# Attention of the fourth layer: 32x32 sub-tiles, head pairs packed into five key blocks, slope and mask added in PSUM

## The chip, the cores and the metric

The kernel runs on one core of a Trainium2 chip. The time is the device time of one execution in microseconds (us), as the median over several executions. Engines: PE is TensorE (PEld its weight loads), DVE VectorE, ACT ScalarE, POOL GpSimd, SP the engine that issues most transfers.

## The reference

The program is a decoder of four layers over x of shape (16, 128, 256), each with an attention, a cross attention and a feed-forward network, and a layer norm ahead of each. The change touches one of the twelve steps, the attention of the fourth layer:

```python
def _L3_attn_ref(x, Wq, Wk, Wv, Wo):          # x: 16 batches, 128 tokens, 256
    slopes = 0.5 ** (exponents * 8.0 / n_heads)            # 16 heads
    rel = pos[None, :] - pos[:, None]
    bias = slopes[:, None, None] * rel[None]
    causal = pos[None, :] <= pos[:, None]
    bias = jnp.where(causal[None], bias, -jnp.inf)
    ...
    scores = jnp.einsum('bhqd,bhkd->bhqk', q, k) / scale   # head size 16
    attn = jax.nn.softmax(scores + bias, axis=-1)
    out = jnp.einsum('bhqk,bhkd->bhqd', attn, v)
    return out.transpose(0, 2, 1, 3).reshape(Bsz, Tlen, H * D) @ Wo.T
x = x + _L3_attn_ref(_layernorm(x), ...)
```

Of the 128x128 scores of a head, the part above the diagonal has no weight. In blocks of 32x32 that leaves 10 of 16 blocks.

## The kernel before

x stays in SBUF as 16 tiles of 128 tokens x 256. The twelve steps run one after the other, each in a `Block` in which every engine has its own program; engines meet by semaphores (`Signal`). The weights of the next step are loaded by SP while a step runs.

The fourth layer's attention is `phase_attn3`, a call of `attn16`. It is a loop (`Fori`) over 4 groups of 4 batches, so that its instructions are written once and run four times. In a group PE first makes the projections of 512 tokens: keys, queries, and values with a column of ones behind each head (`vx`, 17 columns for a head). Keys are stored as `kTm`, eight copies of each half, each with all but one head set to zero, so that one matmul of 128 rows against 512 columns gives the scores of four heads. Then come 16 units u (batch t, four heads q), in a software pipeline over the engines:

- PE `scores` (L429): one matmul of 512 columns. DVE adds the table of slope and mask with a minus sign (L386) and takes the minimum (L388). ACT makes four exponentials of 128x128 (L354).
- PE turns the four probability blocks by matmul with the identity (L437), ACT copies them from PSUM (L342), and PE weighs the values, four matmuls of 17 columns (L448).
- After four units DVE divides by the sum (L393, L396), PE turns the output (L473), ACT copies it (L347), PE multiplies by Wo (L481) and DVE adds to x (L401).

The first layer's attention, `phase_attn0`, which the change leaves as it is, is built otherwise. It is written out for its 16 batches, without a loop. There a token sees only keys of its own block of 32, so that for each head and batch four blocks of 32x32 are wanted. Keys are stored as `km`, two copies (even and odd heads). PE puts a mask into four PSUM banks with `bf16` matmuls against the identity (L743), adds the scores with matmuls on 32x32 tiles of the array (L749, 32 of them for a batch), and weighs the values with matmuls on such tiles (L767, 64 for a batch). DVE takes maximum and difference for all 16 heads at once (L655, L656), ACT makes one exponential (L622), and DVE turns the probabilities in blocks of 32x32 (L663). The projections of the next group are cut in eight jobs (`Turns`, lines L711, L247 and L254), two in each batch, through two PSUM banks.

PE executes its program in order. A matmul of the source in fp32 stands in the trace as two MATMUL records and two weight loads, one in bf16 or a transpose as one of each.

## Time and profile before

| | us |
|---|---|
| median of 3 runs | 2903.48 |
| lowest and highest of them | 2896.97, 2911.37 |
| profiled execution, its own time | 2901.37 |
| span of its trace | 2899.6 |

The span runs from the first to the last instruction of the program. The attention of the fourth layer lies at 2068.9 to 2331.3 us of it, that of the first layer at 6.7 to 141.7 us. The columns of the views are explained with their rows below.

### The profile page before, as it was taken

To read this page: it belongs to the slowest core of one execution; us is meant where nothing else is said; L and a number is where in the kernel's file an instruction comes from. 1 tells how busy PE (TensorE), PEld (TensorE's weight loads), DVE (VectorE), ACT (ScalarE), POOL (GpSimd) and SP (SyncE) were. 2 spreads that over 40 slices of the span, in tenths; PEclk is the share of its full clock that TensorE was granted. 3 is DMA by queue.
4 is the path that set the end of the run, shared out by engine and by line. 5 is a ranking of instruction groups with operands and counts; after the bars stand their busy time and mean duration, and the time that the engine had idled before them with its cause. 6 is when DMAs were issued, how large, how long until landed. Compare 5 with 4: busy or idle time off the path is not lost. (4 is left out here: it accounts for less than half of the span.)

```text
span 2899.6 us, 47449 instructions
## 1 busy us (share of the span) xinstructions
PE 2420.5 (83%) x18302; PEld 1756.8 (61%) x18302; DVE 1596.6 (55%) x3037; ACT 1224.1 (42%) x2256; POOL 341.0 (12%) x315
## 2 busy tenths in 40 slices
PE   7878897899777788799889999939898865599997
PEld 5634446566543455456547667728666644599997
DVE  4423354656345556577645655565445533676764
ACT  3245503444354322455424323435456611366663
POOL 0000000000011000000020321100000000143442
PEclk9888857989888899799999999969989965699998
DMA  2010001000001000200010010000000011466664
GB/s 74 26 43 29 0 20 34 0 1 1 22 22 62 27 0 0 58 1 1 1 26 1 7 51 0 0 29 0 0 0 0 0 44 60 156 209 200 209 200 117
DMA packets 63117, 125.76 MB, mean 43 GB/s; under 512 B 16148, under 2 KB 45973, under 8 KB 62821
## 3 DMA queue, kind: packets, MB, share of 16 engines
q1 hardware_dynamic: 54150, 111.81, 11.6%
q0 software_dynamic: 8832, 12.06, 2.0%
q8 instruction: 95, 1.56, 0.2%
q14 instruction: 40, 0.33, 0.0%
HBM read 110.19 MB, written 15.76 MB: 43 GB/s over the span
## 5 line engine op out<-in xcount | busy, mean ns | idle before, releaser
L247 PE MATMUL ps<-all_xnT,all_w 128*128 128x512 f32 (+2 forms) x496 | 250.4, 645 | 10.0 <-DVEq L1831 5.3
L209 POOL TENSOR_TENSOR all_rstd<-all_mv,all_cst 128x4 f32<-128x4 f32 x56 | 11.2, 200 | 1721.0 <-DVE all_mv L192 1721.0
L3253 PE MATMUL ps<-ffn_xh,ffn_wh 128*128 128x256 f32 x644 | 184.7, 287 | 1.5 <-DVE ffn_xl L3430 1.5
L3253 PE MATMUL ps<-ffn_xh,ffn_wl 128*128 128x256 f32 x644 | 182.9, 284 | 0.0
L3253 PE MATMUL ps<-ffn_xl,ffn_wh 128*128 128x256 f32 x644 | 182.8, 284 | 0.0
L2664 ACT ACTIVATE xattn_sc<-xattn_sc,xattn_mx 128x128 f32<-128x128 f32 x256 | 81.8, 390 | 207.2 <-DVE xattn_mx L2716 207.0
L247 PEld LDWEIGHTS ps<-all_xnT,all_w 128*128 128x128 f32 (+2 forms) x496 | 93.2, 200 | 122.9 <-issue 109.5
L3425 DVE TENSOR_TENSOR ffn_wl<-ffn_fresh,ffn_wh 128x1792 fp32r<-128x1792 f32 x69 | 139.4, 2023 | 26.2 <-ACT ffn_wh L3303 26.2
L1848 DVE SCALAR_TENSOR_TENSOR attn_xc<-attn_cx,all_w,attn_xc 128x512 f32<-128x512 f32 (+1 forms) x144 | 107.4, 750 | 62.5 <-ACT attn_xc L1698 59.1
L254 PE MATMUL ps<-all_w,all_xnT 128*128 128x256 f32 (+3 forms) x384 | 114.5, 446 | 13.5 <-ACT ffn_vec L2389 8.6
L3253 PEld LDWEIGHTS ps<-ffn_xh,ffn_wh 128*128 128x128 f32 x644 | 124.2, 193 | 1.9 <-DVE ffn_xl L3430 1.9
L3253 PEld LDWEIGHTS ps<-ffn_xl,ffn_wh 128*128 128x128 f32 x644 | 124.1, 193 | 0.0
L3253 PEld LDWEIGHTS ps<-ffn_xh,ffn_wl 128*128 128x128 f32 x644 | 124.1, 193 | 0.0
L3303 ACT ACTIVATE ffn_wh<-ffn_fresh 128x1792 fp32r<-128x1792 f32 x69 | 117.0, 1696 | 13.8 <-DMA ffn_fresh<-in_l3f_w 13.8
L2763 PE MATMUL ps<-xattn_qcT,xattn_wq 96*128 96x512 f32 x256 | 110.9, 594 | 0.0
L199 DVE TENSOR_SCALAR all_xn<-all_x,all_mv,all_rstd 128x256 f32 (+1 forms) x224 | 85.8, 446 | 45.5 <-POOL all_rstd L211 45.4
L222 PE MATMUL ps<-all_cst,all_xn 128*128 128x128 f32 x312 | 53.0, 325 | 68.9 <-DVE all_xn L199 67.7
L354 ACT ACTIVATE attn_sc<-attn_sc,attn_mx 128x128 f32<-128x128 f32 x256 | 81.6, 390 | 64.2 <-DVE attn_mx L388 64.1
L2646 POOL TENSOR_TENSOR xattn_qk<-xattn_rot 128x512 f32<-128x512 f32 x68 | 86.2, 1268 | 190.8 <-DVE xattn_rot L2700 190.8
L3290 POOL DMA_INDIRECT x_acc<-ffn_y,ffn_row_i x46 | 79.0, 1717 | 217.0 <-ACT ffn_y L3331 208.4
L187 DVE BATCH_NORM_STATS2 all_bn<-all_x 128x6 f32 (+1 forms) x224 | 78.3, 411 | 44.4 <-DMA all_x<-x_seq 10.4
L254 PEld LDWEIGHTS ps<-all_w,all_xnT 128*128 128x128 f32 x384 | 68.8, 211 | 52.5 <-issue 30.5
(415 smaller groups left out, 6056.6 us busy)
## 6 DMA issues: line engine op xcount, KB each, us to landing
ffn_fresh<-in_l3f_w SPq DMA_DIRECT2D x69, 896.0 KB, 4.8
xattn_ctxT<-in_ctxT SPq DMA_DIRECT2D x17, 512.0 KB, 3.9
xattn_ctx<-in_ctx SPq DMA_DIRECT2D x9, 512.0 KB, 3.9
all_x<-in_x_rows SPq DMA_DIRECT2D x4, 512.0 KB, 7.1
all_x<-x_seq SPq DMA_DIRECT2D x4, 512.0 KB, 5.3
all_w<-in_l2x_o SPq DMA_DIRECT2D x1, 2048.0 KB, 9.2
all_w<-in_l2f_up SPq DMA_DIRECT2D x1, 2048.0 KB, 10.0
x_acc<-all_x SPq DMA_DIRECT2D x1, 2048.0 KB, 7.6
```

What stands on the lines that cost most here:

```text
L199: dve.tensor_scalar(k.xn[:, t, :], k.x[:, i * TG + t, :], k.mv[:, t, 0:1], k.rstd[:, t, 0:1], ALU.subtract, ALU.mult).then_inc(self.xn_rea ...
L247: last = pe.matmul(out, w[:, c, n0:n1], k.xnT[:, c, a:b], start=start and c == 0, stop=stop and c == KC - 1)
L254: last = pe.matmul(out, k.xnT[:, c, t * P:(t + 1) * P], w[:, c, n0:n1], start=c == 0, stop=c == KC - 1)
L354: last = act.activation(sc[:, u % nS, h], sc[:, u % nS, h], ACT.Exp, bias=mx[:, u % nS, h:h + 1], scale=-1.0)
L1848: ins = dve.scalar_tensor_tensor(out, cx[0:n, c % 2, :, j:j + P], tap, out, ALU.mult, ALU.add)
L2646: pool.tensor_tensor(qk[:, n, :], a[:, 0], a[:, 1], ALU.add).then_inc(qk_ready.sem, 1)
L2664: last = act.activation(sc[:, u % nS, h], sc[:, u % nS, h], ACT.Exp, bias=mx[:, u % nS, h:h + 1], scale=-1.0)
L2763: last = pe.matmul((R, S)[e][n % 2][:, :], w, src, start=True, stop=True)
L3253: last = pe.matmul(out, a, b, start=start and n == 0, stop=stop and n == 2)
L3290: pool.indirect_dma_start(acc[:, :], bass.IndirectOffsetOnAxis(ap=row_i[:, at:at + 1], axis=0), y[:, j % 2, v, :], None, compute_op=ALU.ad ...
L3303: act.activation(wh[:, j % 2, piece(q)], fresh[:, piece(q)], ACT.Copy).then_inc(high_ready.sem, 1)
L3425: dve.tensor_tensor(wl[:, j % 2, piece(q)], fresh[:, piece(q)], wh[:, j % 2, piece(q)].bitcast(F32), ALU.subtract).then_inc(low_ready.sem, 1)
```

## The change

`phase_attn3` no longer calls `attn16`, which is gone; it is written in the manner of `phase_attn0`.

- Two heads (2h and 2h+1) share five key blocks of 32. Query block j of the even head needs key blocks 0 to j. The scores of the odd head are written in reversed block order (query block n at the partitions of 3-n), so it needs 4-j blocks there. Together they always fill 5 of 5 blocks: a row of 8 pairs x 5 x 32 = 1280 scores for a batch, in four banks of 320.
- Mask and slope are put into PSUM by PE (L2964, L2965 of the new program), eight matmuls of 320 columns, bf16. The slope is in three bf16 parts, 12 rows. Queries and keys add to them by 64 matmuls on 32x32 tiles (L2976, 32 to 128 columns).
- DVE takes the maximum of each of 40 blocks, then by four small operations the maximum of each head, subtracts it (1280 elements), and turns the probabilities in 32x32 blocks (L2888). ACT makes one exponential of 1280 elements.
- The values are weighed by 160 matmuls on 32x32 tiles (L2997), 10 for a head. Since a tile needs its values at the partitions of its probabilities, SP copies the values of each group three times within SBUF, shifted by 32, 64 and 96 partitions: six transfers for a group (L2793). The first weighing of a group waits for them.
- The loop over groups is gone; the 16 batches are written out. The jobs of the next group go through a single PSUM bank. Keys are stored in two copies for each half and not in eight.
- The table of constants that is loaded at the start grows by 308 columns; the table of slope and mask (2048 columns) that was loaded with the weights of the step gives way to 12 rows of 1280.

```diff
@@ -98,16 +98,38 @@
+    quarter, place = p[:, None] // PAIR, np.arange(SPAN)[None, :] // PAIR
+    cols["mask_five"] = np.where(((place == quarter) | (place == FIVE - 1)) & (np.arange(SPAN)[None, :] % PAIR > p[:, None] % PAIR),
+                                 NEG, 0.0)
+    mine = np.stack([np.arange(FIVE)[None, :] <= quarter, np.arange(FIVE)[None, :] > quarter], 1)
+    cols["five_of"] = mine.reshape(P, 2 * FIVE).astype(np.float64)
+    cols["five_far"] = np.where(mine, 0.0, NEG).reshape(P, 2 * FIVE)
+    cols["group_rows"] = (p[:, None] % QUARTERS == p[None, :] // PAIR).astype(np.float64)
...
+def slope_rows():
+    slopes = 0.5 ** (np.arange(1, AH + 1, dtype=np.float32) * 8.0 / AH)
+    left = np.zeros((QUARTERS, 4, KC, SPAN), np.float32)
+    for j in range(QUARTERS):
+        for i in range(4):
+            for c in range(KC):
+                for n in range(FIVE):
+                    e = int(n > j)
+                    block, mine = (n, j) if e == 0 else (n - j - 1, QUARTERS - 1 - j)
+                    key = (block - mine) * PAIR + np.arange(PAIR)
+                    left[j, i, c, n * PAIR:(n + 1) * PAIR] = np.float32(slopes[8 * c + 2 * i + e]) * key.astype(np.float32)
+    rows = []
+    for _ in range(3):
+        part = (left.view(np.uint32) & np.uint32(0xFFFF0000)).view(np.float32)
+        rows.append(part)
+        left = left - part
+    return np.ascontiguousarray(np.concatenate(rows, 0).reshape(SLOPE_ROWS, 4 * KC * SPAN))
...
-        [(arena[:, 4096:4096 + AH * P], k.ins["alibi"])]
+        [(arena[0:SLOPE_ROWS, at:at + 4 * KC * SPAN], k.ins["slopes"])]
+
+
+FIVE = QUARTERS + 1
+SPAN = FIVE * PAIR
+SLOPE_ROWS = 3 * QUARTERS
...
-    attn16(k, attn16_weights(arena), own, after, lambda quad: bias[:, quad])
+    km = k.sb("km", [P, 2, KC, 2, T])
+    vx = k.sb("vx", [P, 2, QUARTERS, TG, AH, AD + 1])
+    mask = k.sb("mask", [P, KC * SPAN], BF16)
+    group_of = k.sb("group_of", [SLOPE_ROWS, P], BF16)
+    bias = k.sb("bias", [SLOPE_ROWS, 4, KC * SPAN], BF16)
+    sc = k.sb("sc", [P, 2, 4 * KC * SPAN])
+    SB = k.psum[0:4]
+    V, O = k.psum[5:7], k.psum[7]
...
+    FIRST = [(n, 0, u) for n in ("turn", "k", "q", "v") for u in range(2)]
+    order = list(FIRST)
+    for q in range(BATCH):
+        order += first_job(q) + second_job(q)
+
+    norm = Norm(k, (4, 4))
+    jobs = Turns(k, k.psum[4:5], order)
...
+            after(sp)
+            for g in range(GROUPS):
+                for u in range(2):
+                    jobs.wait_freed(sp, ("v", g, u))
+                if g >= 2:
+                    sp.wait_ge(*pv_psum(0, TG * (g - 1)))
+                for d in range(1, QUARTERS):
+                    cut = P - d * PAIR
+                    for dst, src in ((slice(0, cut), slice(d * PAIR, P)), (slice(cut, P), slice(0, d * PAIR))):
+                        sp.dma_start(vx[dst, g % 2, d], vx[src, g % 2, 0]).then_inc(moved[g % 2].sem, 16)
...
+            def keys(g, c):
+                key = ("k", g, c)
+                jobs.wait_full(act, key)
+                for e in range(2):
+                    last = act.activation(km[:, g % 2, c, e, :], jobs.bank(key)[:, :], ACT.Copy, scale=k.c["even16"][:, e:e + 1])
+                last.then_inc(jobs.freed(key), 1)
...
+            def exponentials(q):
+                act.wait_ge(*scores_ready(0, q + 1))
+                act.activation(sc[:, q % 2, :], sc[:, q % 2, :], ACT.Exp).then_inc(probs_ready.sem, 1)
...
+            def subtract_max(q):
+                dve.wait_ge(*scores_psum(0, q + 1))
+                s = k.ps[:, 0:4, 0:KC * SPAN].rearrange("p i (n m) -> p i n m", m=PAIR)
+                chain(dve.tensor_reduce(top[:, :, :], s, AX.X, ALU.max))
+                wide = [P, 4 * KC, 2, FIVE]
+                part = k.c["five_far"].rearrange("p (a n) -> p a n", a=2).unsqueeze(1).broadcast_to(wide)
+                mine = k.c["five_of"].rearrange("p (a n) -> p a n", a=2).unsqueeze(1).broadcast_to(wide)
+                chain(dve.tensor_tensor(top_of[:, :, :, :],
+                                        top[:, :, :].rearrange("p i (c n) -> p (i c) n", c=KC).unsqueeze(2).broadcast_to(wide),
+                                        part, ALU.add))
+                chain(dve.tensor_reduce(mx[:, :, :], top_of[:, :, :, :], AX.X, ALU.max))
+                chain(dve.tensor_tensor(top_of[:, :, :, :], mx[:, :, :].unsqueeze(3).broadcast_to(wide), mine, ALU.mult))
+                chain(dve.tensor_tensor(shift[:, :, :], top_of[:, :, 0, :], top_of[:, :, 1, :], ALU.add))
+                dve.tensor_tensor(sc[:, q % 2, :].rearrange("p (i n m) -> p i n m", i=4, m=PAIR), s,
+                                  shift[:, :, :].rearrange("p (i c) n -> p i (c n)", c=KC).unsqueeze(3)
+                                  .broadcast_to([P, 4, KC * FIVE, PAIR]), ALU.subtract).then_inc(scores_ready.sem, 1)
+
+            def turn_probs(q):
+                dve.wait_ge(*probs_ready(0, q + 1))
+                if q >= 2:
+                    dve.wait_ge(*pv_psum(0, q - 1))
+                dve.transpose(pT[:, q % 2, :], sc[:, q % 2, :]).then_inc(pT_ready.sem, 1)
...
+            norm.vector(dve, 0)
+            subtract_max(0)
+            norm.vector(dve, 1)
+            turn_probs(0)
+            for q in range(BATCH):
+                g, t = q // TG + 2, q % TG
+                if q + 1 < BATCH:
+                    subtract_max(q + 1)
+                if t == 1 and g <= last_group:
+                    norm.vector(dve, g)
+                if q + 1 < BATCH:
+                    turn_probs(q + 1)
+                divide(q)
+                if q >= 1:
+                    add(q - 1)
+            add(BATCH - 1)
...
+            def scores(q):
+                g, t = q // TG, q % TG
+                if q >= 1:
+                    pe.wait_ge(*scores_ready(0, q))
+                if t == 0:
+                    jobs.wait_freed(pe, ("q", g, 1))
+                for i in range(4):
+                    pe.matmul(SB[i][:, 0:KC * SPAN], k.identb[:, :], mask[:, :], start=True, stop=False, skip_group_check=True)
+                    pe.matmul(SB[i][:, 0:KC * SPAN], group_of[:, :], bias[:, i, :], start=False, stop=False,
+                              skip_group_check=True)
+                for c in range(KC):
+                    for e in range(2):
+                        for n in range(QUARTERS):
+                            at = slice(t * P + n * PAIR, t * P + (n + 1) * PAIR)
+                            to, first = (n, 0) if e == 0 else (QUARTERS - 1 - n, QUARTERS - n)
+                            keys_at = slice(t * P, t * P + (n + 1) * PAIR)
+                            out_at = c * SPAN + first * PAIR
+                            for i in range(4):
+                                rows_of = slice(i * PAIR, (i + 1) * PAIR)
+                                last = pe.matmul(SB[i][to * PAIR:(to + 1) * PAIR, out_at:out_at + (n + 1) * PAIR],
+                                                 qT[rows_of, g % 2, c, at], km[rows_of, g % 2, c, e, keys_at], start=False,
+                                                 stop=True, skip_group_check=True)
+                last.then_inc(scores_psum.sem, 1)
+
+            def weigh(q):
+                g, t = q // TG, q % TG
+                pe.wait_ge(*pT_ready(0, q + 1))
+                if q >= 1:
+                    pe.wait_ge(*o_ready(0, q))
+                if t == 0:
+                    jobs.wait_freed(pe, ("v", g, 0))
+                    jobs.wait_freed(pe, ("v", g, 1))
+                    pe.wait_ge(*moved[g % 2](0, 16 * 2 * (QUARTERS - 1) * (g // 2 + 1)))
+                for h in range(AH):
+                    c, i, e = h // 8, h // 2 % 4, h % 2
+                    for b in range(QUARTERS):
+                        for n in range(b, QUARTERS):
+                            j, place = (n, b) if e == 0 else (QUARTERS - 1 - n, QUARTERS - n + b)
+                            rows_of = slice(j * PAIR, (j + 1) * PAIR)
+                            at = (i * KC + c) * SPAN + place * PAIR
+                            last = pe.matmul(V[e][n * PAIR:(n + 1) * PAIR, h // 2 * (AD + 1):(h // 2 + 1) * (AD + 1)],
+                                             pT[rows_of, q % 2, at:at + PAIR], vx[rows_of, g % 2, (b - j) % QUARTERS, t, h, :],
+                                             start=b == 0, stop=b == n, skip_group_check=True)
+                last.then_inc(pv_psum.sem, 1)
...
+            for key in FIRST:
+                if key == ("k", 0, 0):
+                    pe.wait_ge(*own)
+                if key == ("v", 0, 0):
+                    pe.wait_ge(*mask_set(0, 1))
+                    scores(0)
+                JOBS[key[0]](*key[1:])
+            for q in range(BATCH):
+                if q + 1 < BATCH:
+                    scores(q + 1)
+                for key in first_job(q):
+                    JOBS[key[0]](*key[1:])
+                if q >= 1:
+                    turn_out(q - 1)
+                weigh(q)
+                for key in second_job(q):
+                    JOBS[key[0]](*key[1:])
+                if q >= 1:
+                    project_out(q - 1)
+            turn_out(BATCH - 1)
+            project_out(BATCH - 1)
```

PE, a steady stretch of the loop before: three units of four heads each (L437 turns probabilities, L429 makes scores, L448 weighs values).

```order
1120 L437 MATMUL ps<-all_cst,attn_sc 128x128 x4
1121 L429 MATMUL ps<-attn_kTm,attn_qT 128x512
1122 L448 MATMUL ps<-attn_vx,attn_pT 128x17 x4
1123 L433 REGISTER_ALU
1124 L437 MATMUL ps<-all_cst,attn_sc 128x128 x4
1125 L429 MATMUL ps<-attn_kTm,attn_qT 128x512
1126 L448 MATMUL ps<-attn_vx,attn_pT 128x17 x4
1127 L433 REGISTER_ALU
1128 L437 MATMUL ps<-all_cst,attn_sc 128x128 x4
```

PE, one batch of the new program, from the end of its scores to its end (L269 is the projection job, L3007 turns the output, L2997 weighs values, L3013 multiplies by Wo). Ahead of these rows stand eight of L2964 and L2965 and the first rows of L2976.

```order
1207 L2976 MATMUL ps<-attn_km,attn_qT 32x64 x4
1208 L2976 MATMUL ps<-attn_km,attn_qT 32x96 x4
1209 L2976 MATMUL ps<-attn_km,attn_qT 32x128 x4
1210 L2976 MATMUL ps<-attn_km,attn_qT 32x32 x4
1211 L2976 MATMUL ps<-attn_km,attn_qT 32x64 x4
1212 L2976 MATMUL ps<-attn_km,attn_qT 32x96 x4
1213 L2976 MATMUL ps<-attn_km,attn_qT 32x128 x4
1214 L269 MATMUL ps<-all_xnT,all_w 128x512 x2
1215 L3007 MATMUL ps<-all_cst,attn_o 128x128 x2
1216 L2997 MATMUL ps<-attn_vx,attn_pT 32x17 x160
1217 L269 MATMUL ps<-all_xnT,all_w 128x512 x2
1218 L3013 MATMUL ps<-all_w,attn_oT 128x256 x2
```

What was four units of 9 matmuls each, in a loop, with the projections in one piece ahead of them, is now one piece of 8 + 64 + 160 matmuls for a batch, with the projections between, and no instruction of it is run twice.

DVE, scores of units before (L386 adds the table, L388 takes the minimum; L53 and L382 are waits).

```order
1036 L386 SCALAR_TENSOR_TENSOR attn_sc<-ps,all_w 128x512
1037 L53 ISA
1038 L388 TENSOR_REDUCE attn_mx<-attn_sc 128x4
1039 L382 REGISTER_ALU
1040 L386 SCALAR_TENSOR_TENSOR attn_sc<-ps,all_w 128x512
1041 L53 REGISTER_ALU
1042 L388 TENSOR_REDUCE attn_mx<-attn_sc 128x4
```

DVE, one batch of the new program (L209 to L221 are the norm of a later group, which stands in one batch of four, in two groups).

```order
1052 L2870 TENSOR_REDUCE attn_top<-ps 128x40
1053 L2874 TENSOR_TENSOR attn_top_of<-attn_top,all_cst 128x80
1054 L2877 TENSOR_REDUCE attn_mx<-attn_top_of 128x16
1055 L2878 TENSOR_TENSOR attn_top_of<-attn_mx,all_cst 128x80
1056 L2879 TENSOR_TENSOR attn_shift<-attn_top_of 128x40
1057 L2880 TENSOR_TENSOR attn_sc<-ps,attn_shift 128x1280
1058 L209 BN_STATS all_bn<-all_x 128x6 x4
1059 L212 MEMSET all_spare 128x1
1060 L214 BN_AGGR all_mv<-all_bn 128x2 x4
1061 L221 TENSOR_SCALAR all_xn<-all_x,all_mv,all_rstd 128x256 x4
1062 L2888 STREAM_TRANSPOSE attn_pT<-attn_sc 128x1280
1063 L2893 RECIPROCAL attn_rden<-ps 128x16
```

Four pairs of DVE operations of 512 elements become six operations and a transpose, for a whole batch.

## Rows read from the trace of the kernel before

**Rows 1.** The page, part 1: engine, busy us, share of the span, instructions.
```profile
PE 2420.5 (83%) x18302; PEld 1756.8 (61%) x18302; DVE 1596.6 (55%) x3037; ACT 1224.1 (42%) x2256; POOL 341.0 (12%) x315
```

**Rows 2.** Stretches: length, busy PE, PEld, DVE, ACT, POOL, granted clock, DMA.
```profile
2068.90:2088.00 19.10, 14.56 (x40) 8.59 (x41) 8.52 (x21) 8.89 (x14) 1.42 (x3) 0.73 0.00 0
2088.00:2331.30 243.30, 212.32 (x1122) 154.97 (x1120) 130.63 (x252) 145.72 (x384) 4.84 (x8) 0.94 0.00 0
38.80:124.00 85.20, 77.45 (x2634) 56.46 (x2632) 42.82 (x96) 27.88 (x54) 2.41 (x4) 1.00 0.07 22
```

**Rows 3.** Groups, 2060 to 2350 us, by shape: busy us, mean ns, idle before.
```profile
L354 ACT ACTIVATE attn_sc<-attn_sc,attn_mx 128x128 f32<-128x128 f32 x256 | 81.6, 390 | 64.2 <-DVE attn_mx L388 64.1
L429 PE MATMUL ps<-attn_kTm,attn_qT 128*128 128x512 f32 x128 | 69.7, 633 | 0.0
L448 PE MATMUL ps<-attn_vx,attn_pT 128*128 128x17 f32 x512 | 66.0, 263 | 0.0
```

**Rows 4.** Timeline, PE in the first layer's attention: start, us, engine, line, count.
```profile
71.64 0.39 PE L743 MATMUL ps<-attn_mask,all_identb 128*128 128x128 bf16 x4
71.96 0.85 PE L749 MATMUL ps<-attn_km,attn_qT 32*32 32x64 f32 x64
72.74 1.98 PE L247 MATMUL ps<-all_xnT,all_w 128*128 128x512 f32 x4
...
74.88 1.26 PE L767 MATMUL ps<-attn_vx,attn_pT 32*32 32x17 f32 x128
```

**Rows 5.** Groups of the first layer's attention, 0 to 140 us, by shape.
```profile
L663 DVE STREAM_TRANSPOSE attn_pT<-attn_sc 128x512 f32<-128x512 f32 x16 | 11.4, 710 | 16.4 <-ACT attn_sc L622 16.4
...
L655 DVE TENSOR_REDUCE attn_mx<-ps 128x16 f32<-128x512 f32 x16 | 11.0, 689 | 23.1 <-PE ps L749 23.1
...
L622 ACT ACTIVATE attn_sc<-attn_sc 128x512 f32<-128x512 f32 x16 | 10.0, 626 | 15.4 <-DVE attn_sc L656 15.4
```

**Rows 6.** Timeline, PE: a weighing of 128 records that is broken off.
```profile
87.86 1.25 PE L767 MATMUL ps<-attn_vx,attn_pT 32*32 32x17 f32 x127
91.23 0.20 PE L767 MATMUL ps<-attn_vx,attn_pT 32*32 32x17 f32 x1 [2.12 <-issue]
```

**Rows 7.** Stretches between such breaks; columns as in rows 2.
```profile
35.58:61.62 26.04, 25.02 (x762) 17.32 (x763) 14.11 (x34) 8.79 (x17) 1.21 (x2) 0.94 0.02 4
69.49:91.23 21.74, 19.62 (x636) 14.37 (x636) 10.99 (x23) 6.74 (x13) 0.00 (x0) 1.00 0.02 4
91.23:124.15 32.92, 29.06 (x1017) 21.34 (x1018) 15.54 (x30) 9.69 (x19) 0.00 (x0) 1.00 0.11 36
```

**Rows 8.** DMA queues in those three stretches, the same order: packets, MB, share.
```profile
q8 instruction: 6, 0.10, 1.7%
...
q8 instruction: 5, 0.08, 1.6%
...
q8 instruction: 8, 0.13, 1.5%
```

**Rows 9.** Four stretches that end with a break; columns as in rows 2.
```profile
58.28:61.62 3.34, 2.33 (x155) 1.95 (x143) 2.03 (x4) 1.50 (x3) 0.00 (x0) 1.00 0.02 5
66.71:69.49 2.78, 1.88 (x130) 1.45 (x130) 1.33 (x9) 1.94 (x4) 1.21 (x2) 1.00 0.03 6
87.56:91.23 3.67, 1.55 (x131) 1.28 (x130) 1.70 (x3) 1.50 (x3) 0.00 (x0) 1.00 0.02 4
119.76:124.15 4.39, 1.80 (x136) 1.44 (x132) 2.09 (x3) 0.90 (x2) 0.00 (x0) 1.00 0.37 122
```

**Rows 10.** Stretches of one product with Wo (L782 alone): length, PE, PEld, clock, DMA.
```profile
113.60:114.70 1.10, 1.03 (x4) 0.58 (x4) 1.00 0.00 0
135.30:137.40 2.10, 2.07 (x4) 1.17 (x4) 0.50 0.00 0
```

**Rows 11.** DMA issues: KB each, us to landing.
```profile
all_x<-x_seq SPq DMA_DIRECT2D x4, 512.0 KB, 5.3
x_acc<-all_x SPq DMA_DIRECT2D x1, 2048.0 KB, 7.6
```

354 lines of the change are left out of this document (148 added, 206 removed).

## The prediction, made before the changed kernel ran

> **What bounds the kernel now.** I read the page first. PE is busy 83% of the span, far ahead of DVE and ACT [rows 1], but that is an average over twelve steps, so the stretches come next. The step that changes takes 19.1 us up to its first scores and 243.3 us from there: 262.4 us, 9% of the time [rows 2]. In the 243.3 us PE is busy for 212 at a granted clock of 0.94; DVE and ACT are at 131 and 146. PE sets the pace, with short waits for DVE and ACT inside each unit of four heads. That is 243.3 / 16 = 15.2 us for a batch. Where it goes is in the groups: the scores of 512 columns, three of four multiplied by zeros (69.7 us), the values with 128 rows for 17 columns (66.0), and on ACT 256 small exponentials (81.6) [rows 3].
>
> The first layer's attention is built as the new one will be, and gives prices for its parts. It runs at 7.1 us for a batch in steady state: 85.2 us hold 12 batches, PE busy for 77 of them [rows 2].
>
> **Step 1, the work itself.** A batch has now on PE: (a) eight matmuls of 320 bf16 columns. Four of 128 took 0.39 us [rows 4], so 8 x 2.5 / 4 times that is 1.95 us as an upper bound; the row holds a tail of about 0.15, so 1.3 is taken. (b) 64 score matmuls where the row has 32 in 0.85 us [rows 4]: 1.7 us by count, 2.1 by columns (80 on average for 64); 1.8 taken. (c) 160 weighing matmuls where the row has 64 (128 records) in 1.26 us [rows 4]: 3.1 us; the four matmuls in a row that add up in one tile could make it 4.5. 3.0 taken, since the tail comes once. (d) Two projection jobs of 1.8 (1.98 with the tail) [rows 4] in three batches of four, the product with Wo, 1.0 [rows 10], and its turn, 0.3 taken (two matmuls of 128 columns where four took 0.39). Sum 11.0 us, 8.4 in the batches whose jobs only turn x, 7.4 in the last group, which has no jobs. DVE: three passes of 1280 elements at 2.5 x 0.69 to 0.71 [rows 5] = 5.2 us, the wait for the exponential (2.5 x 0.63 = 1.6) [rows 5], and four new operations of 16 to 80 elements and three unchanged ones of at most 256, each below the 0.69 of 512 elements: 0.3 taken, 2.1 in all (4.8 at most). 8.9 us, and a norm in two batches. DVE runs beside PE and is the bound only in the last group. ACT has 1.6 + 0.4 + at most 2.5 of copies: no bound. Against 15.2 us the work alone would gain 4 to 5 us for a batch.
>
> **Step 2, feeding PE.** This is where I leave the sum of work. The weighing that starts at 87.86 us runs for 127 of its 128 records and then PE stands still for 2.12 us before the last one, with "issue" as reason: no semaphore was waited for [rows 6]. I looked for more such breaks, and counted what PE ran between them. From break to break it is 762 + 763 records, then 636 + 636, then 1017 + 1018 [rows 7]; with some waits for semaphores, which are instructions too but no records, that is 1536, 1280 and 2048, or 6, 5 and 8 times 256. And in the same stretches the queue that brings instructions moved exactly 6, 5 and 8 packets [rows 8], of 16 KB each. So PE's program comes in blocks of 256 instructions, one at a time, and PE stands at a block's end when the next has not come. How long a block takes to come is seen where PE ran out: the four stretches of one block that end with a break last 3.34, 2.78, 3.67 and 4.39 us (their counts hold records in flight at the edges) [rows 9], 3.5 on average. In the first layer's attention this hurts little: a batch has some 430 instructions, 1.7 blocks or 5.9 us of fetching for 7.1 us of work, and only a block that falls wholly on a burst of small matmuls comes late.
>
> In the new step a batch has 8 + 2 x 64 + 2 x 160 = 456 matmul records and as many weight loads, 912, and some 40 more for the rest: 950 instructions, 3.7 blocks. At 3.5 us that is 13.1 us for a batch, above the 11.0 of work. The loop before did not pay this: it ran some 2240 records in 243 us. The 640 instructions of a weighing are 2.5 blocks, which PE executes in 3 us and which come in 8. The blocks with the projection jobs last longer than their fetch: end of the weighing, second job, product with Wo, masks and half of the scores is 1.8 + 0.95 + 1.3 + 0.9 = 4.9 us, 1.4 over. So 14.0 to 14.5 us for a batch at the full clock.
>
> The Trainium skill, page "Runtime: NRT & Kernel Launch", section "Instruction fetch mechanics", also tells of 16 KiB blocks of 256 instructions, of which the next is fetched while one runs, and says that this is mostly hidden, as engines dispatch more slowly than the blocks come. For the blocks the trace agrees (6, 5 and 8 of 256); for "hidden" it does not where PE runs 128 small matmuls in 1.3 us. By the page the new step would cost its work alone, which is the first rival.
>
> **Step 3, the clock.** Where PE idles, its clock goes down. After the 4.39 us in which it was busy for 1.80, still at a granted 1.00 [rows 9], the granted clock falls, and a product with Wo takes 2.07 us at 0.50 (1.2 GHz) for 1.03 at 1.00 (2.4 GHz) [rows 10]. In a weighing that is fed block by block PE would be busy some 1.2 us of each 3.5, in all 16 batches. Jobs, masks, scores and products would then run at 1.2 GHz for a part of the time. Fully at 1.2 GHz these 7 to 8 us double, about half of that hidden under the fetching: +4; I take a bit less than half the time, +1.4. So 15.6 us for a batch (bounds 14.0 and 18.0): a little more than the 15.2 of before.
>
> **Step 4, start, boundaries and end.** Start: the projections go through one bank, so that PE waits for ACT's copy between jobs, 0.63 us for 512 elements [rows 5] and twice that for keys, with the waits 0.8 to 1.5 us six times, against some records at the low clock before: 24 us for 19.1 (20 to 28). First weighing: two value jobs and their copies (6 to 9 us with the scores ahead), then six transfers of 1.67 MB in all, issued by SP one after the other, each at least half a microsecond, while nothing else is on SP's queue. 512 KB took 5.3 us and 2048 KB 7.6 [rows 11], so 8 us: 18 us from the first scores to the first weighing (14 to 22). Behind that wait on PE stand all later instructions; DVE and ACT finish two batches' scores meanwhile and wait for it. At the three later group starts the same 8 us of transfer lie beside product, scores and a turn job (about 5 us, more when fed slowly): 0 to 4 us each, inside the bounds above. Then 15 batches at 15.6 = 234 us, the last weighing 8, and turn, copy, product, addition 4.
>
> Sum: 24 + 18 + 234 + 8 + 4 = 288 us for 262.4, +26. The larger table of constants at the start (158 KB more) and the transfer of the table of slope and mask that is gone (1 MB, under the feed-forward before) lie beside other work: 0, up to +0.5 us if the first norm had to wait. The profiled execution took 2901.37 us, 2.1 below the median of 2903.48, so +26 gives 2927 and 2929 by the median.
>
> **The rivals.** (1) Feeding is no limit, blocks come ahead when wanted. Then 11.0, 8.4 and in the last group DVE's 9 us, with waits at the group starts and some low clock: 11.5 on average x 15 = 172, + 20 + 18 + 3 + 4 = 217, 45 less: 2858. For it: the breaks are few: three of the four ends of rows 9 close the stretches in which rows 8 count 19 blocks, and the page's rule. Against it: the breaks sit on multiples of 256 with no exception, and none of the blocks there came in under 2.78 us. 17%. (2) Feeding limits, but a block comes in 3.0 us when PE runs dry at once, and the clock mostly stays: 3.7 x 3.0 = 11.1, 1.5 for the long blocks, 1.0 for the clock and waits: 13.6 x 15 = 204, + 22 + 18 + 7 + 4 = 255 to 262: 2896 to 2903. The 2.78 of rows 9 speaks for it. 20%. (3) The forecast, 50%: 2929 (2915 to 2944). (4) Worse: the pace of the slowest row, 4.39 us with transfers under way, or the low clock throughout: 17.6 x 15 = 264, + 28 + 20 + 9 + 4 = 325 less some overlap, 2955 to 2965. 13%. Slower than before begins where a batch takes more than 14.9 us, since start and first weighing cost some 15 us more than before; without step 2 no single price here reaches that. That the packing does not leave out work is excluded by the rows of the new order: 160 and 64 matmuls, 1280 elements.
>
> **How the numbers follow.** A difference of under 0.5% (14.5 us) can't be told from none here. Rival 1 and the lower edge of rival 2 are faster by more: 19%. Most of rival 2 and the lower edge of the forecast are within: 18%. The rest, 63%, is slower. The range leaves out the better half of rival 1 and the worse half of rival 4, 15% or so: 2864 to 2956.
>
> **What would show it.** On PE: idle time before L2997 and L2976 put down to "issue" of the order of 40 to 60 us, breaks every 256 instructions, some 60 instruction packets in the step, 13 to 16 us from one scores to the next, and a granted clock of 0.6 to 0.85 for 0.94. DVE's passes near 1.5 to 1.7 us; PE's weighing of 320 records spread over 5 to 8 us. I am wrong if that weighing takes 3 to 3.5 us in one piece; then the step lasts about 220 us. I am wrong in step 3 if the granted clock stays above 0.9, and in step 4 if PE waits more than 4 us for the shifted values at the later groups.

## The result, and the profile after

The changed kernel takes 2955.4 us (median of 4 runs, 2954.5 to 2959.4), the kernel before, measured beside it, 2902.5 (2897.0 to 2911.4). The ratio is 1.0162, 95% interval 1.0135 to 1.0189: slower by 1.6%. The profiled execution has a span of 2952.7 us where the one of before had 2899.6, 53.1 more. All of it lies in the changed step: its last addition ends at 2384.10 us, where it ended at 2331.21 before, +52.9.

Stretches of the kernel after (length, busy PE, PEld, DVE, ACT, POOL, granted clock, DMA), up to the first scores and from there, to be held against rows 2:

```profile
2068.90:2092.00 23.10, 13.61 (x36) 5.35 (x37) 3.16 (x13) 6.84 (x12) 1.53 (x4) 0.85 0.00 0
2092.00:2384.90 292.90, 223.77 (x7521) 159.03 (x7520) 113.10 (x199) 45.69 (x65) 3.62 (x6) 0.71 0.10 26
```

ACT went from 146 to 46 us and DVE from 131 to 113, as the change means them to. PE is busy for 224 us, 11 more than before; it runs almost seven times as many matmul records; and its clock is granted at 0.71 where it was 0.94. It also stands idle for 69 us, 31 before. What it waits for stands in the waits of PE in the step (line, what for, us in total, times, longest):

```profile
PE ps L2997 <- issue: 46.5, 26, 2.5
PE ps L2997 <- DMA attn_vx<-attn_vx: 19.0, 4, 5.4
PE ps L2932 <- DVE all_xn L221: 5.1, 1, 5.1
PE ps L269 <- ACT attn_km L2822: 2.7, 2, 1.4
```

L2997 is the weighing. 46.5 us of its idle time, in 26 stops, wait for no semaphore. The DMA queues of the step, first before (2069 to 2331 us), then after (2069 to 2385), show what came meanwhile, packets and MB:

```profile
q8 instruction: 2, 0.03, 0.1%
```

```profile
q8 instruction: 59, 0.97, 1.3%
```

And the timeline of PE shows how it looks in one batch, the first of the third group (start, us, line, count, idle before):

```profile
2245.65 1.78 PE L2976 MATMUL ps<-attn_km,attn_qT 32*32 32x32 f32 x128
2247.36 0.66 PE L2932 MATMUL ps<-all_cst,all_xn 128*128 128x128 f32 x4
2247.86 0.38 PE L3007 MATMUL ps<-all_cst,attn_o 128*128 128x128 f32 x2
2252.95 2.76 PE L2997 MATMUL ps<-attn_vx,attn_pT 32*32 32x17 f32 x189 [4.71 <-DMA attn_vx<-attn_vx]
2257.58 1.98 PE L2997 MATMUL ps<-attn_vx,attn_pT 32*32 32x17 f32 x128 [1.87 <-issue]
2261.32 0.34 PE L2997 MATMUL ps<-attn_vx,attn_pT 32*32 32x17 f32 x3 [1.76 <-issue]
```

A piece that lies between two such stops is always 128 records, which with their 128 loads are 256 instructions. A first piece can be longer (189 here, 255 at 2160.64 us): the end of a block has gone by in it without a stop, so the next block was there already. Three whole pieces as stretches, each from its first record to the next piece:

```profile
2111.28:2115.03 3.75, 2.00 (x128) 1.89 (x128) 0.00 (x0) 0.00 (x0) 0.00 (x0) 0.50 0.02 4
2257.58:2261.32 3.74, 1.98 (x128) 1.87 (x128) 0.00 (x0) 0.00 (x0) 0.00 (x0) 0.50 0.02 4
2372.95:2376.42 3.47, 1.96 (x128) 1.85 (x128) 0.00 (x0) 0.00 (x0) 0.00 (x0) 0.50 0.02 5
```

I count ten whole pieces in the step up to 2384 us: seven are followed by the next after 3.74 to 3.76 us, two after 3.47, and one after 4.01 (2184.05 to 2188.06 us). So where PE has run dry a block of 256 comes every 3.5 to 4.0 us, mostly 3.74; PE works it off in 2.0 at half clock, and the rest is idle. The 59 packets made PE stop 26 times, all in the weighings; elsewhere the next block came in time. That is a correlation still. The experiments ask whether the coming of the blocks is the cause, what the waits for the shifted values and the masks cost, and what part the clock has.

### The profile page after: what moved, and what is told of

Read it like the earlier page. It is cut to its first block and busy times, and to the rows that moved or that the text cites. A ratio compares the mean times of both kernels' runs of the same rounds, so it can differ in the third digit from the quotient of the medians.

```text
span 2952.7 us, 59349 instructions
## 1 busy us (share of the span) xinstructions
PE 2430.2 (82%) x24694; PEld 1762.2 (60%) x24694; DVE 1574.1 (53%) x2976; ACT 1122.3 (38%) x1935; POOL 341.0 (12%) x314
## 5 line engine op out<-in xcount | busy, mean ns | idle before, releaser
L269 PE MATMUL ps<-all_xnT,all_w 128*128 128x512 f32 (+2 forms) x496 | 259.8, 660 | 10.4 <-DVEq L1637 5.3
L269 PEld LDWEIGHTS ps<-all_xnT,all_w 128*128 128x128 f32 (+2 forms) x496 | 93.6, 203 | 121.7 <-issue 102.6
L2997 PE MATMUL ps<-attn_vx,attn_pT 32*32 32x17 f32 x5120 | 71.7, 200 | 65.5 <-issue 46.5
L221 DVE TENSOR_SCALAR all_xn<-all_x,all_mv,all_rstd 128x256 f32 (+1 forms) x220 | 84.6, 448 | 49.7 <-POOL all_rstd L233 49.6
L2997 PEld LDWEIGHTS ps<-attn_vx,attn_pT 32*32 32x32 f32 x5120 | 67.4, 126 | 71.5 <-issue 71.4
L209 DVE BATCH_NORM_STATS2 all_bn<-all_x 128x6 f32 (+1 forms) x220 | 76.9, 412 | 44.9 <-DMA all_x<-x_seq 10.2
```

Source lines behind the costliest of these rows:

```text
L221: dve.tensor_scalar(k.xn[:, t, :], k.x[:, i * TG + t, :], k.mv[:, t, 0:1], k.rstd[:, t, 0:1], ALU.subtract, ALU.mult).then_inc(self.xn_rea ...
L269: last = pe.matmul(out, w[:, c, n0:n1], k.xnT[:, c, a:b], start=start and c == 0, stop=stop and c == KC - 1)
L2997: last = pe.matmul(V[e][n * PAIR:(n + 1) * PAIR, h // 2 * (AD + 1):(h // 2 + 1) * (AD + 1)], pT[rows_of, q % 2, at:at + PAIR], vx[rows_of, ...
```

## The experiments

The expectations name theories by letters. F: PE is held up by the arrival of its instructions. A: the array and its clock set the pace, and the stops are only a symptom. W: the waits for the shifted values and for other engines set the end. M and S are about the masks, C about the clock; they are told where they are used.

Unless said otherwise an edit is one to the changed kernel. The kernel before, timed beside each, had medians from 2901.6 to 2912.7 us, so ratios to it are compared. "Phase" is the changed step in the profiled execution, from the start of the last addition of the step ahead (2067.82 us, both before and after) to the end of its own last addition. It is one execution of each kernel, and for e_quarter_loop it is the slowest of ten (2928.6 us).

| kernel | median us | ratio to before (95%) | phase us |
|---|---|---|---|
| before | 2902.5 | 1 | 263.4 |
| after | 2955.4 | 1.0162 (1.0135 to 1.0189) | 316.3 |
| e_quarter_loop | 2915.9 | 1.0007 (0.9988 to 1.0025) | 279.9 |
| e_quarter_unrolled | 2954.5 | 1.0171 (1.0131 to 1.0210) | 316.3 |
| e_one_group_unrolled | 2923.6 | 1.0066 (1.0044 to 1.0088) | 283.3 |
| e_one_group_loop | 2932.7 | 1.0095 (1.0064 to 1.0126) | 295.9 |
| e_bf16_weigh | 2864.5 | 0.9853 (0.9811 to 0.9895) | 223.2 |
| e_wide_values | 2951.7 | 1.0155 (1.0112 to 1.0198) | 310.9 |
| e_values_first | 2961.1 | 1.0165 (1.0134 to 1.0195) | 314.9 |
| e_masks_grouped | 2952.6 | 1.0137 (1.0106 to 1.0167) | 309.9 |
| e_filled_end | 2963.0 | 1.0198 (1.0167 to 1.0229) | 326.6 |
| e_before_unrolled | 2929.1 | 1.0075 (1.0046 to 1.0105) | 294.2 |
| e_bf16_all_moves | 2853.8 | 0.9792 (0.9758 to 0.9826) | 209.6 |
| e_bf16_masks | 2833.4 | 0.9759 (0.9729 to 0.9788) | 196.2 |

**A small loop in the place of written-out instructions (e_quarter_loop, e_quarter_unrolled).** This pair settles the main question. The same products in the same order with the same addresses, once from a loop and once written out. Both run heads 0 to 3 four times and leave out the products of heads 4 to 15, so they are probes and no kernels for use:

```diff
-                for h in range(AH):
...
+                heads = range(4) if q else range(AH)
+                with pe.Fori(0, 4 if q else 1):
+                    for h in heads:
+                        ...
```

and for its partner

```diff
+                for _ in range(4 if q else 1):
+                    for h in heads:
+                        ...
```

> In the weighing of batches 1 to 15 the products of heads 0 to 3 (160 PE instructions) are run four times by a small loop, in the place of those of all 16 heads written out (640); heads 4 to 15 keep their result of batch 0, so the output is not the reference's. The number of products and loads that PE runs, their shapes, the other engines' work and every wait are those of the changed kernel. Theory F (PE is held up by the arrival of its instructions): a body of 160 instructions lies in one or two blocks of 256 that are still there at the next pass; only some 480 instructions per batch then have to come, 1.9 blocks, and the 46.5 us of issue idle in the weighing shrink to under 15; with less idle PE's clock is granted more of the time. The kernel gets 45 to 90 us shorter than the changed one's 2955. Theory F with a store that keeps nothing (each pass brought in anew): as now, or longer by about 2 us for each jump, 60 jumps, 0 to 120 us longer. Theory A (the array itself, with 32x32 tiles in the same banks, sets the pace, the breaks being its symptom): within 5 us of the changed kernel.

> The partner of the run with the small loop: in the weighing of batches 1 to 15 the products of heads 0 to 3 stand four times in the program, written out, the same 640 PE instructions with the same addresses in the same order as the loop ran them (heads 4 to 15 keep their result of batch 0, so the output is not the reference's). Theory F: as the changed kernel, 2950 to 2960 us, 46 us of issue idle in the weighing, breaks after each 128 records, 59 instruction packets. Rival: the gain of the loop came from its addresses (the same three heads' places four times over, in the banks and in SBUF), not from its instructions: as with the loop, 2910 to 2920.

Measured: written out, time and phase are the changed kernel's. The loop is 48 us faster by the ratios (0.0164 of 2906; their intervals leave some 12 us either way), 39 by the medians, and its phase is 36.4 shorter. The text had 45 to 90 against the changed kernel, so the gain is at or below its lower edge. The weighing's groups (busy us and mean ns, idle before), loop first:

```profile
L2999 PE MATMUL ps<-attn_vx,attn_pT 32*32 32x17 f32 x5120 | 77.0, 198 | 25.7 <-DMA attn_vx<-attn_vx 20.1 <-issue 4.0
```

```profile
L2999 PE MATMUL ps<-attn_vx,attn_pT 32*32 32x17 f32 x5120 | 72.6, 200 | 64.7 <-issue 44.9 <-DMA attn_vx<-attn_vx 19.7
```

The issue idle goes from 44.9 to 4.0 us, the instruction packets from 59 to 31, and the timeline of the loop has the 320 records in one piece:

```profile
2213.90 4.42 PE L2999 MATMUL ps<-attn_vx,attn_pT 32*32 32x17 f32 x320
2218.25 3.60 PE L269 MATMUL ps<-all_xnT,all_w 128*128 128x512 f32 x4
```

With the executed products, addresses and waits equal, only the way in which PE gets its instructions differs. Theory F is shown, theory A and the rival of the addresses fall. Of the 52.9 us that the step had grown, 36.4 go with the loop, and 16.5 stay with 4.0 us of issue idle left. That is by an execution that took 12.7 us more than the loop's median; by its ratio the kernel with the loop is level with the one before. The phase gained 36.4 us where 40.9 of idle went: a weighing in one piece takes 4.2 to 4.75 us at full clock, where 2.65 us held 255 records of the changed kernel. That the clock went up with it, as the text had it, holds only a little: 0.74 from the first scores on, for 0.71.

**A large loop (e_one_group_unrolled, e_one_group_loop).** The jobs of groups 1 to 3 are left out; batches 3 to 14 are written out or run as six passes over two batches:

```diff
...
+        def spread(eng, step):
+            ...
+            with eng.Fori(0, (BATCH - 4) // 2) as i:
+                for q in (3, 4):
+                    step(q, i)
```

> One half of a pair. In the fourth layer's attention the turns and projections of groups 1 to 3 are left out and all 16 batches take their queries, keys and values from group 0 (query rows of batch 0 or 1), so the output is not the reference's; every batch is still written out one after the other. Against the changed kernel this leaves out 12 jobs' groups of PE, ACT and Pool work (3.6 us of PE per batch in the sum) and the later shifting transfers. Theory F (PE is held up by the arrival of its instructions): about 710 to 750 PE instructions per batch are left, 2.9 blocks of 256; at the 3.74 us that a block of 128 products took from start to start in the changed kernel that is 10.8 us, so some 11 to 13 us per batch where the changed kernel has 17.9, the weighing still broken off after each 128 records with 1.5 to 2.5 us of issue behind it, and instruction packets of the phase near 46. Theory A (the array and its clock set the pace, the breaks are only a symptom): about 9 to 12 us per batch. This run alone decides nothing; it is the base of the next.

> The other half: the same work as the run written out (the same part left out), but batches 3 to 14 run as six passes of a loop over two batches, some 1,450 PE instructions in its body, instead of being written out. The executed products, loads, transfers and waits are the same. Theory F: if the body stays where it was once brought in, its passes after the first need no new instructions; the issue idle inside the weighing goes, and the phase gets 12 x 2 to 4 us = 25 to 50 us shorter than written out, with a higher granted clock. If the body does not stay, the breaks are still there and the two runs are alike (theory F then predicts the same spacing, and the packets would show a new fetch in each pass). Theory A: within 5 us of the written-out run, for the array does the same.

The count of instructions in these two texts is wrong. A batch without jobs still has 462 matmul records and as many loads, so 924 instructions and the waits, not 710 to 750, and the loop's body some 1,860. At 3.74 us for 256 that is 13.6 us a batch. Measured written out: 15.5 us from one weighing to the next (2107.71 to 2324.83 us for 14), where the changed kernel has 17.5. The jobs' 3.6 us of PE work a batch left, their instructions are few, and only 2.0 us came back. A rival for that is the clock: without the jobs it is granted at 0.57 from the first scores on, where the changed kernel has 0.71, so what was left ran slower. The run doesn't part the two.

The loop was slower yet, its phase by 12.6 us and its median by 9 (the intervals of the two ratios overlap). Its timeline at two passes, 34 us apart:

```profile
2183.10 2.81 PE L3003 MATMUL ps<-attn_vx,attn_pT 32*32 32x17 f32 x160
2187.28 1.95 PE L3003 MATMUL ps<-attn_vx,attn_pT 32*32 32x17 f32 x128 [1.38 <-issue]
2191.03 0.77 PE L3003 MATMUL ps<-attn_vx,attn_pT 32*32 32x17 f32 x32 [1.79 <-issue]
...
2210.74 0.44 PE L2969 MATMUL ps<-attn_mask,all_identb 128*128 128x320 bf16 x1 [2.00 <-issue]
...
2217.00 2.53 PE L3003 MATMUL ps<-attn_vx,attn_pT 32*32 32x17 f32 x160
2221.18 1.95 PE L3003 MATMUL ps<-attn_vx,attn_pT 32*32 32x17 f32 x128 [1.65 <-issue]
2224.65 0.77 PE L3003 MATMUL ps<-attn_vx,attn_pT 32*32 32x17 f32 x32 [1.52 <-issue]
```

The breaks stand at the same products in each pass (after record 160 and 288 of one weighing, 208 of the other; two later passes add one 128 records earlier), while written out they wander from batch to batch (131, 128, 61, then 180, 128, 12). The phase has 67 instruction packets, 58 written out. So the blocks are counted from the jump's target, every pass brings the body anew, and each of the five jumps back costs up to 2.0 us of its own; the waits of PE give them in all:

```profile
PE ps L3003 <- issue: 46.7, 30, 2.6
PE ps L2969 <- issue: 9.1, 5, 2.0
```

The outcome is the second case of the text: the body does not stay. The Trainium skill, page "Runtime: NRT & Kernel Launch", section "Instruction fetch mechanics", says that a taken branch to a page outside the present window stops the engine until that page has come, and the trace agrees (9.1 us in five jumps). The same section gives PE room for 2,048 instructions and calls that room a first-in, first-out store. Here a body of some 1,860 was brought anew each time, so room of that size did not keep it.

**Half the instructions (e_bf16_weigh).**

```diff
-    vx = k.sb("vx", [P, 2, QUARTERS, TG, AH, AD + 1])
+    vx = k.sb("vx", [P, 2, QUARTERS, TG, AH, AD + 1], BF16)
...
-    pT = k.sb("pT", [P, 2, 4 * KC * SPAN])
+    pT = k.sb("pT", [P, 2, 4 * KC * SPAN], BF16)
...
```

> Exponentials, turned probabilities and values in BF16 for the weighing alone (lower precision, nothing left out). A product of FP32 stands in the program of PE as two pairs of load and product, one of BF16 as one pair, so 320 of some 950 PE instructions per batch go: 2.5 blocks per batch for 3.7. Theory F: at 3.74 us a block 9.2 us, which is under the 11 us of work in the sum, so a batch takes 11 to 14 us for 17.9 and the kernel gets 60 to 110 us shorter. Theory A: the weighing's busy time halves (2.9 us per batch at the two clock levels mixed gives 1.5 to 3 us back), so 25 to 45 us shorter. Theory W (waits for the shifted values and for other engines set the end): under 20 us.

Measured: 91 us under the changed kernel and 93 in the phase, inside theory F's 60 to 110. The weighing's group:

```profile
L2998 PE MATMUL ps<-attn_vx,attn_pT 32*32 32x17 bf16 x2560 | 25.2, 173 | 20.5 <-issue 10.8 <-DMA attn_vx<-attn_vx 9.6
```

Issue idle fell by 35.7 us and the weighing's busy time by 46.5. Theory A's 25 to 45 is exceeded, but the second number alone comes to that, so the run parts the two less well than the loop does; the waits for values halved too (9.6 us for 19.0). It shows what is to be had.

**Twice the columns (e_wide_values).**

```diff
-                             pT[rows_of, q % 2, at:at + PAIR], vx[rows_of, g % 2, (b - j) % QUARTERS, t, h, :],
+                             pT[rows_of, q % 2, at:at + PAIR], vx[rows_of, g % 2, (b - j) % QUARTERS, t, h - e:h - e + 2, :],
...
```

> The weighing's products are 34 columns wide for 17 (a neighbouring head's values beside the head's own, written to places nobody reads), with the same number of PE instructions and the same result. Theory F: the columns lie under the wait for instructions; the phase moves by less than 6 us either way (a block's 128 products take some 0.2 to 0.6 us longer and then wait that much less). Theory A (streaming sets the pace): 320 records of 17 further columns are 5,440 columns, 2.3 us at full clock and 4.5 at half per batch, so 20 to 45 us longer.

Measured: no different in time, the phase 5.4 us shorter. They add only 3 us of busy time over 5,120 records (71.7 and 74.8 us), and the granted clock from the first scores on is 0.76 where it was 0.71, so part of their price may be paid by the clock. Theory A's 20 to 45 us for the columns is excluded. That the waiting for instructions is what hides them is not shown, since they cost next to nothing in busy time either.

**The shifted values (e_values_first).** Turns, then values, then keys and queries:

```diff
-        return [[("turn", g, 0)], [("k", g, 0)], [("q", g, 0)], [("v", g, 0)]][t] if g <= last_group else []
+        return [[("turn", g, 0)], [("v", g, 0)], [("k", g, 0), ("k", g, 1)], []][t] if g <= last_group else []
...
```

> The projection of a group's values is put ahead of that of its keys and queries, nothing is left out, so that the six transfers that shift the values start about a batch earlier. The weighing of batches 0, 4, 8 and 12 waits 5.4, 3.9, 4.7 and 4.9 us for them in the changed kernel, 19.0 in all. Theory W: those waits go or fall under 1 us each for groups 1 to 3 (the first one partly), 12 to 16 us shorter. Theory F: part of what is taken away returns as issue idle, since PE's next block comes only so fast: 5 to 12 us shorter. Rival: the clock is what was lost, not the wait: 0 to 5 us.

Measured: nothing gained, the phase 1.4 us shorter. The waits of PE show that the transfers' 19.0 us are gone and what took their place:

```profile
PE ps L2997 <- issue: 48.2, 31, 2.5
PE ps L269 <- ACT attn_km L2822: 6.8, 5, 1.4
...
PE ps L2964 <- DVE attn_sc L2880: 4.2, 1, 4.2
PE ps L269 <- ACT attn_qT L2828: 2.7, 4, 0.7
```

Two jobs in a row through the one bank wait for ACT's copies, the first scores' subtraction is now late, and issue idle rose by 1.7; with 0.7 for a copy of the values that is 12.7 us of the 19.0. All four jobs of keys and queries now stand in one batch, and the last batch of a group has none. Theory W's 12 to 16 us is not met, nor is theory F's 5 to 12; the 1.4 us lie in the range of the third case, but its reason, the clock, is not borne out (0.72 from the first scores on, for 0.71). The edit put other waits in the place of those that it took away, so it doesn't tell what the waits for the values cost by themselves.

**Masks and slopes (e_masks_grouped).**

```diff
                 for i in range(4):
                     pe.matmul(SB[i][:, 0:KC * SPAN], k.identb[:, :], mask[:, :], start=True, stop=False, skip_group_check=True)
+                for i in range(4):
                     pe.matmul(SB[i][:, 0:KC * SPAN], group_of[:, :], bias[:, i, :], start=False, stop=False,
                               skip_group_check=True)
```

> The four mask products of a batch (128 rows of the array) and its four slope products (12 rows) are issued in two groups of four, not alternating; nothing is left out. In the changed kernel the eight follow each other at 0.24 us at full clock and 0.375 at half, 1.9 and 3.0 us a batch. Theory M (each change between a product of 128 rows and one of 12 empties the array): the eight take 0.5 to 0.8 us less per batch at full clock, 8 to 14 us in all, less what comes back as issue idle, so 3 to 11 us shorter. Theory S (the 320 columns are all: 320 columns at 2.4 GHz would be 0.133 us, at 1.2 GHz 0.267, and the rest of the spacing is a fixed cost of each product): spacing unchanged, under 2 us either way.

Measured: the phase 6.4 us shorter, the ratio by 0.25%. The timeline, grouped, at half and at full clock:

```profile
2189.89 1.27 PE L2964 MATMUL ps<-attn_mask,all_identb 128*128 128x320 bf16 x4
2191.10 1.24 PE L2966 MATMUL ps<-attn_bias,attn_group_of 12*128 12x320 bf16 x4
...
2207.56 0.71 PE L2964 MATMUL ps<-attn_mask,all_identb 128*128 128x320 bf16 x4
2208.20 0.71 PE L2966 MATMUL ps<-attn_bias,attn_group_of 12*128 12x320 bf16 x4
```

From start to start it is 0.16 us a product (0.64 for four) at full clock, 0.30 at half. In the changed kernel they alternate and stand 0.24 and 0.375 apart:

```profile
2244.93 0.30 PE L2965 MATMUL ps<-attn_bias,attn_group_of 12*128 12x320 bf16 x1
2245.17 0.31 PE L2964 MATMUL ps<-attn_mask,all_identb 128*128 128x320 bf16 x1
2245.41 0.30 PE L2965 MATMUL ps<-attn_bias,attn_group_of 12*128 12x320 bf16 x1
```

So each change between a product of 128 and one of 12 rows costs 0.08 us: 0.64 us a batch, some 10 in all, of which 6 arrived in the phase; the 0.25% alone lies within the two intervals. Theory M is borne out in size. The PSUM bank isn't the reason: a mask product and the slope product behind it go to one bank, the next mask product to another, and both stand 0.24 us behind their neighbour. But the weights change together with the rows, and the run doesn't part these two. The Trainium skill, page "TensorEngine Tiling (Array Packing)", section "Key Properties", says that a change of the tiling mode, not merely of the tile, drains the array. The trace agrees in so far as the spacing shrinks by 0.08 us where neighbours have the same number of rows; whether 12 rows are another mode than 128 the page doesn't say.

**The clock (e_filled_end).** Two projections of no use in each of the last four batches, which have no jobs:

```diff
+                if q >= BATCH - TG:
+                    project(pe, k, k.psum[4][:, :], wk, 0, P)
...
```

> In batches 12 to 15 of the changed kernel, which have no projection jobs of a next group, two projections are run again at the places where the jobs of earlier batches stand, their result unused: eight in all, 1.98 us each at full clock and 3.78 at half, so 15.8 to 30 us of further PE work; nothing is left out. In the changed kernel the granted clock is 0.50 from 2337 us to the end of the phase at 2384. Theory C (wide products are what brings the clock back, and the low clock costs as much as the work): the clock of batches 13 to 15 is 1.00 for half of the time or more, masks, scores and the product with Wo take 4.3 us a batch for 8.5, and the 16 us of added work cost 0 to 10 us. Rival: the clock does not follow from them, or it isn't what the batches wait for: 15 to 30 us slower.

The stretch from 2337 us to the end, changed kernel first:

```profile
2337.00:2384.00 47.00, 35.69 (x1255) 25.46 (x1254) 14.50 (x25) 3.85 (x6) 0.00 (x0) 0.54 0.01 3
```

```profile
2337.00:2392.00 55.00, 44.17 (x1286) 27.84 (x1284) 14.99 (x25) 3.85 (x6) 0.00 (x0) 0.79 0.01 3
```

The clock rose from 0.54 to 0.79. The eight added projections took 1.9 to 3.8 us each, 23 in all, and the phase got 10.3 us longer; the kernel did by 10 by its ratio and by 8 by its median, which the intervals don't set apart from none. So over half of the added work was paid back, by the clock or by hiding under the fetches. Theory C's 0 to 10 us is met at its edge, and the rival's 15 to 30 is not. It is no gain, but it says that the low clock is a cost of its own. In the changed kernel it did come back once in this stretch without wide jobs, for some 3 us (0.67 from 2340 to 2350 us), and is 0.50 from 2350 us on; with them it is 0.66 to 0.99 in each 10 us of batches 13 to 15.

**The loop of the kernel before, written out (e_before_unrolled).** The edit is to the kernel before, on the four engines of `attn16`:

```diff
-            with pe.Fori(0, GROUPS) as i:
+            for i in range(GROUPS):
```

> The kernel before, with the loop over four groups in its first layer's attention written out on all engines; executed work the same, nothing left out. There PE's blocks of 256 instructions hold wide products (128 rows, 17 to 512 columns) and last over 8 us each. Theory F as far as it goes: a block that lasts longer than the 3.7 us in which the next comes costs nothing to bring, so within 5 us of the kernel before, with some 30 more instruction packets. Rival: every break in straight code costs (the end of a block stops PE for 1 to 2 us however long it lasts): 15 to 40 us slower.

The expectation names the wrong layer: this loop is that of the fourth layer's attention itself, the step that the change replaces. It should have been left untouched by theory F as stated, and it got slower, by 0.75% or 22 us (31 in the profiled phase), inside the rival's 15 to 40. But not for the rival's reason. Until 2331 us the packets went from 2 to 8, and no matmul of PE waits for issue in either; four stops of weight loads that the trace puts down to issue (11.4 us in all) stand at the turns behind a group's first scores, the first two at 2091.07 and 2162.74 us, where the loads wait 2.78 us for ACT in the loop. What differs is the clock, in two halves of the old phase, before first:

```profile
2068.90:2200.00 131.10, 112.91 (x540) 80.78 (x540) 69.67 (x139) 74.68 (x192) 3.84 (x7) 0.87 0.00 0
2200.00:2331.30 131.30, 113.97 (x622) 82.77 (x621) 69.48 (x134) 79.92 (x207) 2.42 (x4) 0.97 0.00 0
```

```profile
2068.90:2200.00 131.10, 114.96 (x515) 81.42 (x515) 65.14 (x130) 70.84 (x184) 3.63 (x6) 0.82 0.00 1
2200.00:2331.30 131.30, 117.77 (x510) 84.44 (x509) 60.34 (x115) 67.90 (x176) 2.42 (x4) 0.79 0.00 1
```

Written out, the same products run with a clock of 0.79 in the second half where the loop had 0.97. At one place in the second group PE waits for the exponential for 1.26 us in the loop and 1.29 written out; after it the weighing of 8 products takes 0.96 us in the one and 1.73 in the other. Why the clock falls in one and not in the other isn't settled. It is no chance of one execution: the mean clock of the whole kernel is 0.872 to 0.876 in all six runs written out, and 0.877 to 0.887 in the eleven of the kernel before beside them. So about 0.8% of this kernel's time goes along with it, with the matmuls the same and their waits nearly so.

**The best version (e_bf16_all_moves, e_bf16_masks).** Queries and keys in BF16 as well (320 fewer instructions in the weighing, 128 in the scores), masks grouped, with the values first and without:

```diff
-    qT = k.sb("qT", [P, 2, KC, T])
-    km = k.sb("km", [P, 2, KC, 2, T])
+    qT = k.sb("qT", [P, 2, KC, T], BF16)
+    km = k.sb("km", [P, 2, KC, 2, T], BF16)
...
```

> Probabilities, values, keys and queries in BF16 for the scores and the weighing (lower precision, nothing left out), the values projected first, and masks and slopes in two groups. With the weighing alone in BF16 the kernel took 2864.5 us, 91 under the changed one, with 10.8 us of issue idle and 9.6 of waits for the shifted values left, and the scores' 256 PE instructions per batch still there. Theory F: 128 fewer instructions per batch (some 500 left, 2.0 blocks) end the remaining issue idle, the waits for the values go, the scores take 0.9 us less per batch: 15 to 35 us shorter than with the weighing alone, 2830 to 2850. Theory A: only the scores' 14 us at most of PE work, 2850 to 2860; if the chain over DVE (8.9 us of work per batch) and ACT already sets the pace, within 5 us of 2864.

> As the run with queries, keys, probabilities and values in BF16, the values first and masks and slopes in two groups, but with the projections in the changed kernel's order (keys, queries, values); lower precision, nothing left out. It tells whether putting the values first is of use once PE has fewer instructions to wait for. With the values first the kernel stood at 0.979 of the kernel before; in FP32 the same move took 19 us of waits away and gave nothing, because PE then waited for ACT's keys and queries and for the blocks. If that holds here too: 0.975 to 0.983 of the kernel before. If the waits for the shifted values (9.6 us with the weighing alone in BF16) are lost in full again: 0.981 to 0.985. If the keys' and queries' waits were the worse ones: 0.970 to 0.976.

Measured: the old order is the better one, by 0.3% at the edge of the intervals and by 13 us in the phase. Its 0.9759 lies in two of the last text's ranges, that of the order being of no use and that of the keys' and queries' waits being the worse ones; with the values first PE waited 6.8 us for the copies of keys where it waits 2.7 now. e_bf16_masks beats both kernels, the one before by 68 us (2901.6 beside it), at the price of BF16 in the attention. Without the values first its weighing waits 11.0 us for them and it is no slower for it, if anything faster:

```profile
L2999 PE MATMUL ps<-attn_vx,attn_pT 32*32 32x17 bf16 x2560 | 24.9, 173 | 24.0 <-issue 13.0 <-DMA attn_vx<-attn_vx 11.0
```

## Why the prediction was right, and where its sizes were off

The direction and the mechanism held. The time, 2955.4, lies in the range of 2864 to 2956 by 0.6 us, and that is luck: it is 26 us above the forecast of 2929 and outside that case's own 2915 to 2944. It is the time of rival 4, which had the same mechanism at a worse price and a chance of 13%. Its 17.6 us a batch is what came, but not for its reasons: no block took 4.39 us, and the clock was not low throughout.

One sum of the prediction doesn't hold. With 24, 18, 8 and 4 us beside the 15 batches the step gets slower than 262.4 us where a batch takes more than 13.9 us, not 14.9; 14.9 is where it is slower by the 14.5 us that can be told.

The terms of step 4's sum, counted from 2068.9 us as in rows 2, against the timeline of PE, whose marks are these rows and the last addition on DVE, which ends at 2384.10 us:

```profile
2107.85 1.99 PE L2997 MATMUL ps<-attn_vx,attn_pT 32*32 32x17 f32 x133 [5.38 <-DMA attn_vx<-attn_vx]
...
2369.72 1.85 PE L2997 MATMUL ps<-attn_vx,attn_pT 32*32 32x17 f32 x118
...
2377.75 2.07 PE L3013 MATMUL ps<-all_w,attn_oT 128*128 128x256 f32 x4
```

| term | forecast | measured |
|---|---|---|
| start to first scores | 24 | 23.1 |
| first scores to first weighing | 18 | 15.9 (2091.97 to 2107.85) |
| 15 batches | 234 (15.6 each) | 261.9 (17.5 each) |
| last weighing | 8 | 8.0 |
| tail | 4 | 6.4 |
| sum | 288 | 315.2 |

The whole miss is the third line, and has these parts.

- **Step 1, the work.** Scores (1.78 with the tail) and jobs (1.98) came as priced; DVE's three passes took 1.49 to 1.51 us, 4.5 in all for 5.2. The masks and slopes were mis-sized: 1.9 us at full clock for 1.3, since the row of the first layer held masks of one shape alone and not the alternation with 12 rows, which costs 0.64 a batch. The weighing in straight code ran 255 records in 2.65 us at full clock, 3.3 for 320 against 3.0.
- **Step 2, the feeding.** Right in kind, and now shown by the pair of the small loop: 59 packets for some 60, 46.5 us of issue idle for 40 to 60, breaks only at multiples of 256 instructions. The block was mis-sized: mostly 3.74 us for 3.5, which is 0.9 us a batch. Its 3.7 blocks are 13.9 us of a batch's 17.5; the rest is not the coming of blocks alone.
- **Step 3, the clock.** 0.71 from the first scores on, inside the 0.6 to 0.85. Its price of 1.4 us a batch was probably too low. Whole batches ran at half clock, there was no measured share to set it by, and I took "a bit less than half" of the worst case. From 2337 us on, where no batch has projection jobs, the clock is 0.54.
- **Step 4, the boundaries.** The waits for the shifted values at the later groups were 3.94, 4.71 and 4.92 us for 0 to 4; by my own mark this step was wrong. The transfers took 4.2 to 4.5 us each to land, six of them one after the other. That is 13.6 us, 0.9 a batch, which the sum had inside its bounds and not in the 15.6. e_values_first took them away and gained 1.4 us, but with other waits in their place, so their share of the missing time stays open.

Per batch that leaves 0.6 (masks), 0.3 (weighing), 0.9 (block), up to 0.9 (waits at the group starts) and the clock for the missing 1.9, and part of each hides under the others. The split between them isn't measured.

Rival 1 was wrong by more than its premise. With the issue idle gone (e_quarter_loop) the kernel took 2916 us and not 2858: the phase is 279.9 us where the rival's 217 would be. The weighing from a loop takes 4.2 to 4.75 us at full clock and 5.4 at half, the waits for values are 20 us, and the clock is at 0.74 still. Even with those stops gone the kernel in this probe only draws level with the one before. Its sum has some low clock, but nothing for a step that is granted 0.74 with the issue idle gone. What lowers the clock there isn't settled: the first layer's attention ran its small products at 1.00 [rows 2].

## What to carry over

Count PE's instructions before its columns. In straight code 256 of them came each 3.5 to 4.0 us here where PE had run dry, mostly 3.74, and an FP32 product of 32x32x17 is four (two loads, two matmuls); cutting wide work into many such tiles pays only where a block of 256 lasts that long, or the tiles run from a loop small enough to stay (160 instructions did, some 1,860 did not). Halving the weighing's instructions by BF16 gained 91 us. And price the clock by what a trace grants: products were twice as long at 0.50 here, and eight added wide ones cost less than half of their length. A wait that a trace shows need not be worth its length once something else takes its place.

## What the runs showed of the hardware that I had not expected

- A loop too large to stay was worse than straight code: the blocks start again at the jump's target, and the jump costs up to 2.0 us of its own (e_one_group_loop).
- Alternating products of 128 and of 12 rows of the array cost 0.08 us for each change at either clock (0.24 for 0.16 us, 0.375 for 0.30); the weights change with the rows there (e_masks_grouped).
- The granted clock of one stretch can differ between two programs with the same matmuls and nearly the same waits, 0.97 and 0.79, beside a kernel that is 22 us slower (e_before_unrolled).
- Twice the columns in each small product cost nothing that can be told, with the clock at 0.76 for 0.71 (e_wide_values), and 23 us of added wide products only some 10 in the phase (e_filled_end).
